# Expert layers of a Perceiver stack: inverted slot table, row gather and scatter inside the block loop

## The diff under test

The scatter of token rows into slots is gone, and with it the zeroed table. The token rows are stored to DRAM once, in token order. DVE splits each slot number into its block and its row in the block and makes one-hot matrices of both; TensorE multiplies them (one matmul per 128 picks), which turns the table of slots by pick into one of picks by slot. From it come two lists, token_of and row_of. In the block loop GpSimd gathers block b's 128 token rows by token_of and scatters block b-5's 128 result rows by row_of, so that the results lie in order of pick and token; unused slots go to rows behind those. The combining block then loads whole tiles with plain DMAs by SyncE, with four PSUM banks in place of two. All four chunks of the shared expert are in the router block, and so is the norm, with logits made chunk by chunk.

```diff
-            blank = sb(k, ctx, "blank", [P, D])
...
-            sp.dma_start(k.rows_in.rearrange("(n p) d -> p n d", p=P), bcast(blank[:, :], 1, MAX_BLOCKS)).then_inc(k.s_blank, 16)
...
-    RX, RY = 4, 4
+    RX, RY, BACK = 4, 4, 5
...
-        layer_norm(k, k.x, k.h, prefetch)
...
+            ln = Norm(k, pre, sem, k.x, k.h, own=(spare[:, 0:4 * CH].rearrange("p (u a c) -> p u a c", u=2, a=H2),
+                                                  spare[:, 4 * CH:6 * CH].rearrange("p (u c) -> p u c", u=2), p_u[:, 0:1, :], p_u[:, 1:2, :]))
...
+                for n in range(NT // 2):
+                    sp.wait_ge(sem["copied"], n + 1)
+                    sp.dma_start(rows_in.rearrange("(n p) d -> p n d", p=P)[:, 2 * n:2 * n + 2, :], rows[:, 2 * n:2 * n + 2, :]).then_inc(s_x, 16)
                 for e in range(E):
                     load(sp, e, 1, s_we)
...
+                ln.mean(pe, 0)
+                ln.mean(pe, 1)
+                ln.var(pe, 0)
...
+                logits(0)
+                ln.var(pe, 2)
+                logits(1)
+                ln.var(pe, 3)
+                logits(2)
+                logits(3)
...
-                for c in range(front):
+                for c in range(NCH):
...
+                for j in range(top):
+                    pe.wait_ge(sem["sorted"], j + 1)
+                    for t in range(NT):
+                        mm = pe.matmul(p_id, oh_row[:, j, t, :], oh_block[:, j, t, :], start=j == 0 and t == 0, stop=j == top - 1 and t == NT - 1, skip_group_check=True)
+                mm.then_inc(sem["listed"], 1)
...
-                for t in range(NT):
-                    for j in range(top):
-                        g.indirect_dma_start(out=k.rows_in[:, :], out_offset=bass.IndirectOffsetOnAxis(ap=slots[:, j, t:t + 1], axis=0),
-                                             in_=rows[:, t, :], in_offset=None).then_inc(s_x, 16)
...
+                def sort_out(j):
+                    v.wait_ge(s_x, 16 * NT // 2)
+                    v.tensor_tensor(oh_row[:, j, :, :], bcast(partf[:, 0, j, :], 2, P), bcast(counts[:, :], 1, NT), ALU.is_equal)
+                    chain(v.tensor_tensor(oh_block[:, j, :, :], bcast(partf[:, 1, j, :], 2, NB), bcast(counts[:, 0:NB], 1, NT), ALU.is_equal))
+                    v.tensor_tensor(oh_block[:, j, :, :], oh_block[:, j, :, :], bcast(dest[:, j, :], 2, NB), ALU.mult).then_inc(sem["sorted"], 1)
...
+                def make_lists():
+                    v.wait_ge(sem["listed"], 1)
...
+                    v.tensor_copy(row_of[:, :], listf[:, 0, :])
+                    v.tensor_scalar(token_of[:, :], listi[:, :], T - 1, None, ALU.bitwise_and)
...
                 place()
-                for c in range(1, front):
+                own_blocks()
+                for c in range(1, NCH):
+                    if c <= top:
+                        sort_out(c - 1)
                     for m in range(M):
                         shared_hidden(v, sem, p_u, M * c + m)
-                    shared_add(v, sem, p_d, c, 0)
+                    shared_add(v, sem, p_d, c)
+                make_lists()
...
-            @block.sync
-            def _(sp):
-                sp.wait_ge(s_x, 16 * NT * top)
-                for b in range(NB + 7):
+            @block.gpsimd
+            def _(g):
+                g.wait_ge(s_x, 16 * NT // 2)
+                for b in range(NB + BACK):
                     if b < NB:
                         if b >= RX:
-                            sp.wait_ge(sem["turned_x"], b - RX + 1)
-                        sp.dma_start(xb[:, b % RX, :], k.rows_in[ts(b, P), :]).then_inc(s_b[b % RX], 16)
-                    if b >= 7:
-                        sp.wait_ge(sem["y_copied"], b - 6)
-                        sp.dma_start(rows_out[ts(b - 7, P), :], yb[:, (b - 7) % RY, :]).then_inc(s_y[(b - 7) % RY], 16)
+                            g.wait_ge(sem["turned_x"], b - RX + 1)
+                        g.indirect_dma_start(out=xb[:, b % RX, :], out_offset=None, in_=rows_in[:, :],
+                                             in_offset=bass.IndirectOffsetOnAxis(ap=token_of[:, b:b + 1], axis=0)).then_inc(s_b[b % RX], 16)
+                    if b >= BACK:
+                        n = b - BACK
+                        g.wait_ge(sem["y_copied"], n + 1)
+                        g.indirect_dma_start(out=rows_out[:, :], out_offset=bass.IndirectOffsetOnAxis(ap=row_of[:, n:n + 1], axis=0),
+                                             in_=yb[:, n % RY, :], in_offset=None).then_inc(s_y[n % RY], 16)
...
+        p_c = ps(k, ctx, "p_c", [P, 4, CH])
...
+            by_tile = rows_out[0:top * T, :].rearrange("(j n p) d -> n p j d", j=top, p=P)
+            for t in range(NT):
+                if t >= RG:
+                    sp.wait_ge(sem["combined"], t - RG + 1)
+                sp.dma_start(back[:, t % RG, :, :], by_tile[t]).then_inc(s_g[t % RG], 16)
...
-                for j in range(top):
-                    g.indirect_dma_start(out=back[:, t % RG, j, :], out_offset=None, in_=rows_out[:, :],
-                                         in_offset=bass.IndirectOffsetOnAxis(ap=slots[:, j, t:t + 1], axis=0)).then_inc(s_g[t % RG], 16)
...
-            for c in range(front, NCH):
-                shared_pe(pe, sem, p_g, p_u, p_d, c, front)
...
-    sparse_experts(k, "L0", 8, 512, 2, None, 3)
+    sparse_experts(k, "L0", 8, 512, 2, None)
...
-    sparse_experts(k, "L3", 7, 256, 3, ("L3_ffn_gate_b", "L3_ffn_biases"), 4)
+    sparse_experts(k, "L3", 7, 256, 3, ("L3_ffn_gate_b", "L3_ffn_biases"))
```

More of the change, by code:

```diff
@@ L39 @@
 F8_WIDE = 3 * 2048
-MAX_BLOCKS = 54
 class Kit:
@@ L157, with __init__ @@
     SEMS2 = "".join(f" lm_{n}" for n in STEPS.split())
-    def __init__(self, k, ctx, sem, src, dst, banks=1, name="ln"):
+    def __init__(self, k, ctx, sem, src, dst, banks=1, name="ln", own=None):
         self.k, self.src, self.dst, self.banks, self.ring = k, src, dst, banks, dst.shape[2] // CH
         self.sem = {f"ln_{n}": sem[f"{name}_{n}"] for n in self.STEPS.split()}
+        if own:
+            self.square, self.rstd, self.p_mean, self.p_var = own
+            return
         self.square = sb(k, ctx, name + "_square", [P, 2, H2, CH])
@@ L695, in router, with sparse_experts @@
     k.prefix = old
-def sparse_experts(k, layer, E, I, top, biases, front):
+def sparse_experts(k, layer, E, I, top, biases):
     nc = k.nc
@@ L713, in sparse_experts @@
         before = sb(k, ctx, "before", [P, P])
-        counts = sb(k, ctx, "counts", [P, 64])
-        rows = sb(k, ctx, "rows", [P, NT, D])
-        slots = sb(k, ctx, "slots", [P, top, NT], I32)
+        counts = sb(k, ctx, "counts", [P, P])
+        dest = sb(k, ctx, "dest", [P, top, NT])
+        unused = sb(k, ctx, "unused", [P, NB])
+        spare = sb(k, ctx, "rows", [P, max(NT * D, top * NT * P)])
+        rows = spare[:, 0:NT * D].rearrange("p (t d) -> p t d", d=D)
+        token_of = sb(k, ctx, "token_of", [P, NB], I32)
+        row_of = sb(k, ctx, "row_of", [P, NB], I32)
         route = sb(k, ctx, "route", [P, top, NT])
@@ L721, in sparse_experts @@
         s_we = nc.alloc_semaphore(k.prefix + "experts_loaded")
-        s_x = nc.alloc_semaphore(k.prefix + "rows_scattered")
-        rows_out = nc.dram_tensor(k.prefix + "rows_out", (NB * P, D), F32, kind="Internal").ap()
+        s_x = nc.alloc_semaphore(k.prefix + "rows_stored")
+        rows_in = nc.dram_tensor(k.prefix + "rows_in", (T, D), F32, kind="Internal").ap()
+        rows_out = nc.dram_tensor(k.prefix + "rows_out", (top * T + NB * P, D), F32, kind="Internal").ap()
         gate, up, down = (k.dram[f"{layer}_ffn_{n}"] for n in ("gate", "up", "down"))
@@ L731, in load, with shared_pe @@
             sp.dma_start(wd[:, e:e + n, :].rearrange("p e (m o) -> p (e m) o", m=M), down[e:e + n].rearrange("e (m p) o -> p (e m) o", p=P)).then_inc(sem, 16)
[L733 to L739, removed]
-        layer_norm(k, k.x, k.h, prefetch)
-        n_r = 48 + 16 * len(biases or ())
-        def shared_pe(pe, sem, p_g, p_u, p_d, c, done):
+        n_r = 80 + 16 * len(biases or ())
+        def shared_pe(pe, sem, p_g, p_u, p_d, c):
             for m in range(M):
-                n = M * (c - done) + m
+                n = M * c + m
                 if n >= 2:
@@ L753, in shared_pe @@
                     mm.then_inc(made, 1)
-            if c > done:
-                pe.wait_ge(sem["added"], c - done)
+            if c > 0:
+                pe.wait_ge(sem["added"], c)
             for m in range(M):
-                pe.wait_ge(sem["hidden"], M * (c - done) + m + 1)
+                pe.wait_ge(sem["hidden"], M * c + m + 1)
                 for o in range(H2):
@@ L771, in shared_hidden, with shared_add @@
             v.tensor_tensor(hid[:, n % M, :], sg[:, n % 2, :], p_u[:, n % M % 2, :], ALU.mult).then_inc(sem["hidden"], 1)
-        def shared_add(v, sem, p_d, c, done):
-            v.wait_ge(sem["down"], c - done + 1)
+        def shared_add(v, sem, p_d, c):
```

(139 more changed lines are left out.)

8 lines of the change are left out of this document (removed).

## The computation

```python
def moe(x):                                    # x: tokens x 256, after layer norm
    p = softmax(x @ gate_w)                    # one weight per expert
    idx = top_k(p + bias)                      # 2 of 8, or 3 of 7
    w = p[idx] / sum(p[idx])
    routed = sum_j w_j * expert[idx_j](x)      # expert(x) = (silu(x @ g) * (x @ u)) @ d
    return routed + shared_expert(x)
x = x + moe(layer_norm(x))
```

## Baseline

| quantity | before |
|---|---|
| median of three executions | 3419.49 us (3416.70 to 3420.05) |
| the profiled execution's own time | 3442.91 us |
| span of that execution | 3441.1 us |
| busy share of PE, PEld, DVE, ACT, POOL | 82%, 49%, 55%, 41%, 27% |
| mean granted TensorE clock | 0.915 |
| layer 0 mixture: norm and router, block loop, combining | 560 to 681, 681 to 918, 918 to 971 us |
| layer 3 mixture: norm and router, block loop, combining | 3060 to 3188, 3188 to 3365, 3365 to 3441 us |

### Its profile

The page is one execution under the profiler, slowest core; times in us unless marked ns, Lnnn a source line. Parts: engine busy times, 40 slices in busy tenths (PEclk is TensorE's granted clock), DMA queues, the critical chain, the costliest instruction groups (busy, mean ns, idle before and its releaser), DMA issues. The chain is left out here.

```text
span 3441.1 us, 45938 instructions
## 1 busy us (share of the span) xinstructions
PE 2825.3 (82%) x16624; PEld 1693.8 (49%) x16624; DVE 1875.5 (55%) x2398; ACT 1394.7 (41%) x2464; POOL 921.0 (27%) x733
## 2 busy tenths in 40 slices
PE   7999986899987988789979875587896777785894
PEld 5888864356554647433336432244532333342784
DVE  2333334222258827334479697868755999962341
ACT  3333335121255526222265453465565555530222
POOL 0111100300214512000005300004503999945005
PEclk9999997999998989899989997788998899887997
DMA  6000002311110000200000000000001221222223
GB/s 220 0 0 0 0 7 104 119 43 45 52 40 1 2 20 2 79 1 0 18 1 2 14 0 0 1 19 2 2 25 64 86 85 73 86 74 72 79 83 104
DMA packets 88659, 139.96 MB, mean 41 GB/s; under 512 B 12081, under 2 KB 70449, under 8 KB 83890
## 3 DMA queue, kind: packets, MB, share of 16 engines
q1 hardware_dynamic: 80818, 116.73, 10.0%
q0 software_dynamic: 7680, 20.98, 2.0%
HBM read 105.57 MB, written 32.11 MB: 40 GB/s over the span
## 5 line engine op out<-in xcount | busy, mean ns | idle before, releaser
L2673 PE MATMUL ssm_p_y<-ctxT,ident 128*128 128x512 f32 x512 | 271.3, 685 | 90.0 <-POOL ctxT L2710 82.9
L2719 POOL TENSOR_TENSOR h<-ssm_u,ssp_bc 128x1024 f32<-128x1024 f32 x128 | 297.9, 2361 | 0.0
L2695 ACT ACTIVATE ssm_p_h<-ssp_delta,ss_decay 128x256 f32<-128x256 f32 x512 | 213.7, 463 | 193.7 <-DVE ctxT L2753 165.0
L2673 PEld LDWEIGHTS ssm_p_y<-ctxT,ident 128*128 128x128 f32 x512 | 108.5, 219 | 244.2 <-issue 116.3
L2750 DVE TENSOR_TENSOR_SCAN ssm_p_h<-ssm_p_h,h 128x1024 f32<-128x1024 f32 x88 | 201.2, 2286 | 6.7 <-POOL h L2719 6.4
L559 DVE TENSOR_REDUCE xw_nmax<-xw_p_s 128x8 f32<-128x1024 f32 x32 | 39.2, 1225 | 237.1 <-PE xw_p_s L490 237.1
L580 POOL TENSOR_TENSOR xw_prob<-xw_prob,xw_rsum 128x1024 f32<-128x1024 f32 x32 | 60.7, 1896 | 370.7 <-DVE xw_rsum L566 370.7
L1329 POOL MEMSET ctxT<- 128x512 f32 x3 | 1.6, 526 | 567.2 <-POOLq L61 567.2
L467 PE MATMUL xw_p_q<-h,xw_m_h 128*128 (+1 forms) x1024 | 117.0, 275 | 1.3 <-PEq L61 1.3
L475 PE MATMUL xw_p_q<-xw_u,xw_vo_h 128*128 128x128 f32 x1024 | 117.1, 275 | 0.7 <-ACT xw_u L540 0.7
L475 PEld LDWEIGHTS xw_p_q<-xw_u,xw_vo_h 128*128 128x128 f32 x1024 | 115.6, 192 | 2.2 <-ACT xw_u L540 2.2
(11 more groups left out here) (650 smaller groups left out, 6771.0 us busy)
## 6 DMA issues: line engine op xcount, KB each, us to landing
ssp_bc<-ss_bc_rows SPq DMA_DIRECT2D x32, 1024.0 KB, 4.7
expert_rows_in<-xw_blank SPq DMA_DIRECT2D x1, 6912.0 KB, 22.0
L3b_x<-expert_rows_in SPq DMA_DIRECT2D x54, 128.0 KB, 2.0
L3f_rows_out<-L3b_y SPq DMA_DIRECT2D x54, 128.0 KB, 1.7
L0b_x<-expert_rows_in SPq DMA_DIRECT2D x39, 128.0 KB, 2.0
L0f_rows_out<-L0b_y SPq DMA_DIRECT2D x39, 128.0 KB, 1.7
L0f_wg<-in_L_ffn_gate SPq DMA_DIRECT2D x9, 512.0 KB, 10.1
L0f_wu<-in_L_ffn_up SPq DMA_DIRECT2D x9, 512.0 KB, 10.0
```

The source lines that it names most:

```text
L2673: mm = pe.matmul(p_y[:, 2 * half:2 * half + 2, :].rearrange("p e t -> p (e t)"), k.ident[:, :], weighed[s % RING][:, ts(half, CH)], start= ...
L2695: i = act.activation(p_h[:, s % 2, ts(e, CT)], delta[:, e, ts(c, CT)], ACT.Exp, scale=decay[:, 1, E4 * s + e:E4 * s + e + 1])
L2719: g.tensor_tensor(tiles(drive[s % RING]), u[:, c % 2, :, :], bcast(bcs[:, s // QUARTER, 0, s % QUARTER, :], 1, E4), ALU.mult).then_inc(sem ...
```

## On the chip

New time over old: 0.9859, so faster.

| quantity | after |
|---|---|
| median | 3369.03 us (3368.53 to 3373.13, four executions) |
| ratio to the kernel before, 95% interval | 0.9859 (0.9841 to 0.9876) |
| kernel before, plain executions beside it | 3418.18 us (3416.70 to 3420.05, four executions) |
| the profiled execution's own time | 3368.53 us |
| mean granted TensorE clock | 0.924 |

The kernel became 49 us faster.

The account below looks back on a forecast made before the run. GpSimd's indirect DMAs were taken to bound layer 3's router end and combining, TensorE its block loop. Combining 38 plus router 9 minus loop 7, layer 0 at zero, gave 40 us: 3380 us, 8 times in 10 between 3350 and 3418.

Parts of the forecast that it names:

- combining: Layer 3's combining block: 48 gathers (60 us) leave, plain loads feed TensorE, about 38 us remain, a gain of 38.
- layer 0: Layer 0: fourth shared chunk and list matmuls lengthen the router block, combining saves about 25 us; net zero, give or take 10.
- the router: Layer 3's router block: 60 us of partly overlapped scatters leave, 96 list matmul passes (19 us) come; 9 us gained.
- the loop: Layer 3's block loop: GpSimd needs 2.5 us a block against 3.3, TensorE stays the limit; 7 us allowed for late rows, tail.
- this other side: Block loops: VectorE stalls enter 93 blocks at 0.6 us each, 56 us more, 3436 us; slower by over 0.2% given 0.15.

## Looking back

### Why the time came out below the forecast, and which terms held

The main cause of the 49 us is layer 3, the last sublayer: with the new mixture there alone the kernel took 3365.1 us against 3418.9, with it in layer 0 alone 3420.6. Within layer 3, GpSimd's 1.25 us for each 128 rows had set the pace of two stretches, and both were freed. In the traces layer 3 is 51.6 us shorter than the same old code in a second profile: 26.6 us behind the block loop, where TensorE had waited 34.9 us for gathered rows and now waits 15.4, 22.8 us in the router block, at whose end it had waited 41.5 us for scattered rows and now waits 6.4, and 2.2 us in the loop. With results stored by slot again and gathered in the combining block in both layers, and the rest of the change kept, the kernel took 3409.4 us, 40 us more than with the whole change: behind the loops that cost 26 us in layer 3 and 17 in layer 0 (other stretches were some 4 us shorter). So scattering result rows inside the loop, under TensorE's work, is what shortens both combining blocks; in layer 0 the longer router block takes that back. The router's part of layer 3's gain was not undone in a run by itself; it is read from the waits.

That the forecast of 40 us came so near the 49 measured is in part luck. Two terms were too good (combining by 11 us, layer 0 by 9), and three too bad (the router by 14, the loop by 9, two unchanged sublayers by 7, which the sum did not have).

- *"Combining in layer 3 falls from 76 to 38 us, a gain of 38."* The mechanism was right; the size was off. In a second profile of the old layer 3 (the kernel with the new mixture in layer 0 alone) there were 70.1 us from the last result copy to the end, and the new code has 43.5: a gain of 26.6. The old figure held standstills of VectorE of that one profiled execution, and the forecast had no place for the 9.6 us in which GpSimd closes the block loop after 108 indirect DMAs, before the combining block can begin. With a drain put before the last five scatters, that gap fell to 2.4 us and the stretch to 38.0.
- *"Layer 3's router gains 9."* This is the term that was furthest off: it gained 22.8 (129.9 to 107.1). The 96 list matmuls were priced at 195 ns, from the 64 logits matmuls (12.5 us), most of which ran at a granted clock of 0.50 (1.2 GHz). They took 10.8 us, 113 ns each, right behind the shared expert's matmuls at a granted clock of 1.00 (2.4 GHz); at 1.00 the logits matmuls of the new router took 116 ns too. That is 8 of the 14 us. Where the other 6 lie stays open: the forecast gives only the 9, and not the sum behind it. The norm inside the router block brings the first shared matmul 6 us forward (33.2 us after the start against 39.3), but that does not last: the shared expert ends 90.1 us after the start, in the second profile of the old code 88.4, because TensorE waits 9.2 us for VectorE on the way, 5.2 in the old code, and works at a lower speed right behind these waits (eight of its matmuls take 6.1 us there, 3.7 in the old code). In the first profile of the old code, from which the forecast was made, it ended only 95.9 us after the start, behind standstills of VectorE that the second profile does not have; the forecast may have counted from there.
- *"Layer 0 comes to zero, give or take 10."* Held, at the dear end: the new one takes 406.7 us against 397.5 for the old one in a second profile (the kernel with the new mixture in layer 3 alone). The router grew by 25 us (the fourth shared chunk, 64 list matmuls of 8.9 us, barrier and first gather), the stretch behind the loop shrank by 17.
- *"TensorE stays the limit in the block loop; 7 us for late rows and the tail."* The limit held: 173.0 to 170.8 us in layer 3, 234.0 to 235.2 in layer 0, with GpSimd busy 102 us in the former. The tail was more than 7: 9.6 and 7.2 us, already inside the figures behind the loops; in the loops themselves the allowance was not used.
- *"VectorE's standstills under GpSimd's indirect DMAs may enter the loop, 3436 us."* They did not. The second profile of the old combining stretch, with the same 48 gathers, has none, nor does the new loop with 108 indirect DMAs. They show in that one execution alone, which ran 24 us longer than the plain ones, and their cause stays open; the price of this other side was taken from it.

Added up, layer 3's -51.6 us and layer 0's +9.2 make -42.4; the measured difference is -49.2. The missing 7 us lie in two sublayers between the mixtures that the change does not touch: self-attention and the LoRA mixture run 3.2 and 3.9 us shorter behind the new layer 0 than behind the old one (215.8 to 212.6 and 283.3 to 279.4 us in the traces). Together the two are 7 us shorter in all four kernels with the new layer 0. The cause stays open; it is why the new layer 0, 9 us longer itself, costs the program only 2 to 4 us.

### What to carry to other kernels

An indirect DMA of 128 rows held GpSimd for 1.25 to 1.29 us, issue included, wherever it stood, so it was worth moving from the stretches where GpSimd set the pace to the loop, where two of them a block took 2.6 us beside the 3.2 that TensorE needed, although the number of indirect DMAs in layer 3 rose from 48 + 48 to 54 + 54. When GpSimd has issued many of them in a block, look at the gap between its last issue and the first instruction of the next block: a drain placed five DMAs before the end of each of the two loops took 10 us off this kernel. And an old stretch that is to be the base of a forecast needs a second profile when the first ran longer than the plain executions.

### What the runs showed of the hardware

- From the end of GpSimd's last indirect DMA in a block to the first instruction of the next block there were 4.7 us after 48 of them, 7.2 after 78 and 9.6 after 108: a line of 0.8 us and 0.08 us for each. An explicit drain held GpSimd for 6.8 us after 73 of them and 9.2 after 103, both on that line, and with a drain before the last five 2.4 us were left, above the line's 1.2; what the rest of that is was not tried.
- The rows of GpSimd's indirect DMAs end before the data are there: the first gather's row ends at 3150.5 us, and the matmul that waits for it starts at 3152.4, 1.9 us later. The Trainium skill, "Perfetto Trace Analysis", section "DMA Instruction — SWDGE (GPSIMD)", says that the profiler's end is when the last processor of GpSimd has written the descriptors, not when the data have moved. The trace agrees.
- 96 matmuls with a new 128x128 weight each and 54 columns ran at 113 ns apiece at a granted clock of 1.00. The 192 matmuls of the old combining took 31.2 to 34.2 us of TensorE's time, those of the new one 24.2, over stretches with a granted clock of 0.87 in place of 0.70 to 0.82: the same work, fed without a pause for each tile.
